# One matmul and eight row transfers in place of eight matmuls and two copies for the shift of a cross attention

### Which function is being tuned?

```python
q = (dst @ Wq.T).reshape(B, T_q, H, D_K)      # dst = layernorm(x)
k = (src @ Wk.T).reshape(B, T_k, H, D_K)      # src = context
v = (src @ Wv.T).reshape(B, T_k, H, D_K)
scores = jnp.einsum('bqhd,bkhd->bhqk', q, k)
scores = scores + bias[None]                  # relative position
scores = jnp.where(mask, scores, -1000000000.0)
attn = jax.nn.softmax(scores, axis=-1)
out = jnp.einsum('bhqk,bkhd->bqhd', attn, v).reshape(B, T_q, H * D_K)
x = x + out @ Wo.T
```

### What does the change do?

One matmul with `cm` (128 x 8) as the stationary side turns all eight columns into eight rows of one bank. ScalarE copies them into the staging tile `shift` (8 x 128), and SyncE moves each row to its place in `q2` by a transfer of its own, 512 bytes each. The maxima are stored in the order of the staging tile's rows. SyncE issues the eight transfers at the end of the slot in which S lies, after the key and context transfers of that slot and before those of the next. The scores wait for the eight transfers instead of the two copies. So that there is room for the tile, the reciprocal of the denominators is written into `oN` and multiplied in place, and `oR` goes. In the schedule S counts 0.3 once instead of 0.6 twice.

```diff
-    oR = sb("oR", [P, DM], F32)
+    shift = sb("shift", [PAIRS, P], F32R)
...
-        yield from (((j, 0, "S", i), 0.6) for i in range(2))
+        yield (j, 0, "S", 0), 0.3
...
-    SHIFT = [(0, 0, "S", i) for i in range(2)]
+    SHIFT = [(0, 0, "S", 0)]
...
             pe.wait_ge(cm_ready, j + 1)
-            for z, p in enumerate((0, 1, 4, 5) if i == 0 else (2, 3, 6, 7)):
-                mm = pe.matmul(bank(n)[:, z * P:z * P + P], cm[:, p:p + 1].to_broadcast([P, P]), s["identr"][:, :],
-                               start=True, stop=True, skip_group_check=True)
+            mm = pe.matmul(bank(n)[0:PAIRS, 0:P], cm[:, :], s["identr"][:, :], start=True, stop=True, skip_group_check=True)
...
             pe.wait_ge(ql_ready, b + 1)
-            pe.wait_ge(shift_out, 2 * b + 2)
+            pe.wait_ge(shift_in, 128 * (b + 1))
...
         elif kind == "S":
-            row = slice(64 - 64 * i, 65 - 64 * i)
-            if i == 0:
-                act.wait_ge(ql_ready, j + 1)
-            act.activation(q2[row, par, i:HG:2, :], bank(n)[row, :].rearrange("p (a f) -> p a f", a=2), ACT.Copy)\
-               .then_inc(shift_out, 1)
+            if j:
+                act.wait_ge(shift_in, 128 * j)
+            act.activation(shift[:, :], bank(n)[0:PAIRS, 0:P], ACT.Copy).then_inc(shift_staged, 1)
...
-                                   mx[:, par, i, c:c + 1]).then_inc(maxed, 1)
+                                   mx[:, par, PAIR_ROW[i], c:c + 1]).then_inc(maxed, 1)
...
-            v.reciprocal(oR[:, :], bank(n)[:, 0:DM]).then_inc(r_out, 1)
-            v.wait_ge(r_out, j + 1)
+            rows = oN[:, :, par * TQ:par * TQ + TQ]
             if j >= 2 and j % 2 == 0:
                 v.wait_ge(work_full, place[(j - 1, 0, "Y", 0)] + 1)
-            v.tensor_tensor(oN[:, :, par * TQ:par * TQ + TQ], oT[:, :].rearrange("p (g q) -> p g q", g=HG),
-                            oR[:, :].rearrange("p (g q) -> p g q", g=HG), ALU.mult).then_inc(o_norm, 1)
+            v.reciprocal(rows, bank(n)[:, 0:DM].rearrange("p (g q) -> p g q", g=HG)).then_inc(r_out, 1)
+            v.wait_ge(r_out, j + 1)
+            v.tensor_tensor(rows, oT[:, :].rearrange("p (g q) -> p g q", g=HG), rows, ALU.mult).then_inc(o_norm, 1)
...
+    PAIR_ROW = [4 * (p // 2 % 2) + 2 * (p // 4) + p % 2 for p in range(PAIRS)]
+
+    def sp_shift(sp, j):
+
+        sp.wait_ge(ql_ready, j + 1)
+        sp.wait_ge(shift_staged, j + 1)
+        for p in range(PAIRS):
+            row = slice(64, 65) if p // 2 % 2 == 0 else slice(0, 1)
+            sp.dma_start(q2[row, j % 2, p // 2, p % 2 * P:p % 2 * P + P].bitcast(F32),
+                         shift[PAIR_ROW[p]:PAIR_ROW[p] + 1, :].bitcast(F32)).then_inc(shift_in, 16)
...
             for x in splits(g):
                 if x + 1 < B * NC:
                     sp_chunk(sp, x + 1)
+            for use in slots[g]:
+                if use[2] == "S":
+                    sp_shift(sp, use[0])
```

More of the change, by code:

```diff
@@ L160, in cross_attention @@
     k_hi, k_lo, v_out, maxed = sem("k_hi"), sem("k_lo"), sem("v_out"), sem("maxed")
-    shift_out, r_out, y_out = sem("shift_out"), sem("r_out"), sem("y_out")
+    shift_staged, shift_in, r_out, y_out = sem("shift_staged"), sem("shift_in"), sem("r_out"), sem("y_out")
     mneg_ready, near_ready = sem("mneg_ready"), sem("near_ready")
@@ L225, in bank_read @@
         i = count[use]
-        return {"K": (k_lo, 2 * i + 2), "V": (v_out, i + 1), "A": (maxed, i + 1), "S": (shift_out, i + 1),
+        return {"K": (k_lo, 2 * i + 2), "V": (v_out, i + 1), "A": (maxed, i + 1), "S": (shift_staged, i + 1),
                 "D": (r_out, i + 1), "Y": (y_out, i + 1)}[use[2]]
@@ L512, in dve_use @@
             v.tensor_tensor_reduce(bank(n)[:, 0:w], bank(n)[:, 0:w], bias, 1.0, -3e38, ALU.add, ALU.max,
-                                   mx[:, par, i, c:c + 1]).then_inc(maxed, 1)
+                                   mx[:, par, PAIR_ROW[i], c:c + 1]).then_inc(maxed, 1)
             if c == NC - 1 and i == PAIRS - 1:
                 v.wait_ge(maxed, 8 * NC * (j + 1))
-                at_least(v, shift_out, 2 * j)
+                at_least(v, shift_staged, j)
                 v.tensor_reduce(cm[:, :], mx[:, par, :, :], AX.X, ALU.max, negate=True).then_inc(cm_ready, 1)
```

### What does the profiler show before the change?

One profiled execution on the slowest core, in us unless ns is written; L12 is line 12 of the kernel. 1 busy time (PEld: TensorE's weight loads), 2 busy tenths in 40 slices (PEclk: granted clock), 3 DMA queues, 4 the chain that ended last, 5 costly groups with the idle time before them and its releaser, 6 DMA issues.

```text
span 1326.0 us, 35964 instructions
## 1 busy us (share of the span) xinstructions
PE 1280.7 (97%) x14430; PEld 1107.6 (84%) x14430; DVE 969.7 (73%) x2499; ACT 823.0 (62%) x1549; POOL 639.5 (48%) x507
## 2 busy tenths in 40 slices
PE   9699999999999999999999999979999999999997
PEld 8488988988988898898898887768788888888885
DVE  7766677677676667757767754779888888888888
ACT  6267767767767767777777676756544444444443
POOL 4553333442443434333344213643376777777764
PEclk9899999999999999999999999999999999999999
DMA  5243233223223323323322235100101101110000
GB/s 171 60 120 79 68 79 86 75 65 85 77 71 92 76 72 85 79 68 80 86 73 66 68 76 168 67 1 1 64 1 64 65 22 43 65 64 1 1 1 32
DMA packets 72101, 86.73 MB, mean 65 GB/s; under 512 B 19600, under 2 KB 59264, under 8 KB 70656
## 3 DMA queue, kind: packets, MB, share of 16 engines
q1 hardware_dynamic: 71568, 84.31, 23.4%
q10 hardware_dynamic: 368, 0.14, 0.0%
HBM read 55.04 MB, written 3.15 MB: 44 GB/s over the span
## 4 chain that ended last, share of the span: by engine, by line
PE 79%; DVE 9%; issue 5%; POOL 4%; ACT 3%; POOLq 0%; ACTq 0%; DVEq 0%
PE ps L1865 12%; PE ps L1832 11%; PE ps L372 11%; PE ps L381 8%; PE ps L438 8%; PE ps L387 7%; PE ps L423 7%; PE ps L424 6%; DVE kHL L503 3%; POOL f_acc L1691 1%; ACT kHL L463 1%; PE ps L394 1%; DVE ps L512 1%; PE ps L1844 1%; PE ps L404 1%
## 5 line engine op out<-in xcount | busy, mean ns | idle before, releaser
L491 ACT ACTIVATE pT<-ps,mcols 128x512 f32<-128x512 f32 (+1 forms) x416 | 309.1, 775 | 96.6 <-PE ps L424 55.9
L557 POOL TENSOR_TENSOR cL<-ctx,cH 128x1024 fp32r<-128x1024 f32 (+2 forms) x63 | 120.6, 1914 | 425.9 <-ACT cH L450 425.9
L503 DVE TENSOR_TENSOR kHL<-ps,kHL 64x512 fp32r<-64x512 f32 (+2 forms) x256 | 146.7, 573 | 176.2 <-ACT kHL L463 171.6
L512 DVE CUSTOM_DVE_ANT_0 ps<-ps,mneg 128x512 f32<-128x512 f32 (+1 forms) x384 | 231.7, 650 | 34.9 <-PE ps L387 32.4
L423 PE MATMUL ps<-qh,kHL 128*128 128x256 f32 (+1 forms) x832 | 220.1, 287 | 0.1
L424 PE MATMUL ps<-q,k 128*128 128x256 f32 (+1 forms) x832 | 215.4, 282 | 0.0
L387 PE MATMUL ps<-kHL,qh 128*128 128x512 f32 (+2 forms) x512 | 176.0, 375 | 9.2 <-issue 3.7
L1737 ACT ACTIVATE f_part<-ps,f_gate 128x256 f32<-128x256 f32 x256 | 107.4, 471 | 110.9 <-PE ps L1865 99.1
L1757 DVE SCALAR_TENSOR_TENSOR f_vh<-ps,f_gate,f_vh 128x128 f32<-128x128 f32 x448 | 157.3, 351 | 20.5
L1691 POOL TENSOR_TENSOR f_acc<-f_acc,f_part 128x512 f32<-128x512 f32 x128 | 165.5, 1293 | 13.8 <-ACT f_part L1737 13.7
L463 ACT ACTIVATE kHL<-ps 64x512 fp32r<-64x512 f32 (+2 forms) x256 | 127.5, 498 | 57.4 <-PE ps L372 52.9
(11 more groups left out here) (214 smaller groups left out, 2852.9 us busy)
## 6 DMA issues: line engine op xcount, KB each, us to landing
k<-kHL SPq DMA_DIRECT2D x192, 128.0 KB, 2.4
ctx<-in_ctxT SPq DMA_DIRECT2D x32, 512.0 KB, 4.5
vraw<-in_vw SPq DMA_DIRECT2D x8, 1024.0 KB, 5.2
oraw<-in_ow SPq DMA_DIRECT2D x8, 1024.0 KB, 7.8
ctx<-in_ctxT SPq DMA_DIRECT2D x16, 321.0 KB, 3.4
ctx<-in_ctxT SPq DMA_DIRECT2D x16, 256.0 KB, 3.7
m<-in_mask SPq DMA_DIRECT2D x16, 200.1 KB, 4.4
qkw<-in_qkT SPq DMA_DIRECT2D x1, 2048.0 KB, 7.7
```

The lines of the kernel that those rows point to most:

```text
L491: act.activation(pT[0:kw, g % PTR, c], psS[0:kw, u % 3, :], ACT.Exp, bias=s["mcols"][0:kw, 1, t, b:b + 1], scale=s["mcols"][0:kw, 0, t, b: ...
L503: v.tensor_tensor(kHL[par][other, 2 * i + g, k0:k0 + w], bank(n)[rows, 0:w], kHL[par][rows, 2 * i + g, k0:k0 + w].bitcast(F32), ALU.subtra ...
L512: v.tensor_tensor_reduce(bank(n)[:, 0:w], bank(n)[:, 0:w], bias, 1.0, -3e38, ALU.add, ALU.max, mx[:, par, i, c:c + 1]).then_inc(maxed, 1)
```

### How fast was the old version?

| | before |
|---|---|
| median of three runs | 1330.42 us (1326.41 to 1333.34) |
| profiled execution, its own time | 1327.74 us |
| its span | 1326.0 us |
| TensorE matmul, busy | 1280.7 us, 97% |
| VectorE, busy | 969.7 us, 73% |
| ScalarE, busy | 823.0 us, 62% |
| GpSimd, busy | 639.5 us, 48% |
| PE, share of the chain that ended last | 79% |
| TensorE in the stretch 160 to 800 us (cross attention) | 633.22 of 640 us |
| granted clock in that stretch | 1.00 |

### Faster or slower?

Slower: a run takes 6.5% more time than it did.

The changed kernel takes 1414.99 us, the median of four runs (1411.84 to 1419.03), against 1330.62 us before in the same comparison: a ratio of 1.065 (95% interval 1.061 to 1.069), 84 us slower.

The account below looks back on a forecast made before the run. The prediction took TensorE to bound the kernel and summed 1330 - 14 (matmuls saved) + 22 (standstills) + 4 (start) = 1342 us. It put the likeliest time at 1338 us, range 1318 to 1352 us.

Parts of the forecast that it names:

- The direction: Whole kernel: slower by over 0.5%, chance 0.52; within 0.5%, 0.28; faster by over 0.5%, 0.2.
- the mechanism of the late keys: Batch boundary: row transfers on SyncE precede the next batch's first key transfers, so keys land at 166.9 and TensorE stands.
- Saved on TensorE: Shift of each batch: one matmul replaces eight taking 1.09 us, saving about 0.9 us, 14 us over 16 batches.
- Issue of the eight rows: SyncE, before the next batch's first keys: about 0.62 us per transfer, from near 158.9 until about 163.9.
- The hope that a transfer of 512 bytes is issued faster: Row transfers on SyncE: a transfer of one row may be issued a little faster; one reason for 1338 us.
- Standstill at a boundary: Scores at each of 15 batch boundaries: TensorE stands for about 1.5 us awaiting keys, plus 22 us.
- other waits would shrink: TensorE's standstills: part is taken up by other waits that shrink; one reason for 1338 us as likeliest.
- The start: First batch, once: the last four query stores go after the row issues, delaying the first exponential, plus 4 us.
- The strongest way to the other side: Batch boundaries: rows issued and landing so much sooner that keys are in time, about 1320 us; faster by over 0.5%: 0.2.

### Why was the prediction wrong?

The change made the kernel 84 us slower (1330.62 to 1414.99 us) because eight row transfers hold SyncE's queue for 4.99 us ahead of the next batch's first keys, and TensorE stands 50.7 us in all for those keys. With the rows behind the keys, in four transfers instead of eight, and nothing else altered, the kernel took 1346.76 us: 68 us of the loss gone. The forecast was 1338 us, in a range of 1318 to 1352 us. The direction and the mechanism of the late keys held. The standstill was sized too small, and two costs were left out: the slow clock behind it, and the new order of the pieces.

- Saved on TensorE, forecast 0.9 us a batch and 14 us in all: held in the main. With late keys and moved pieces both undone, TensorE was busy 11.1 us less than before (1269.6 for 1280.7), and the kernel took 1319.02 us against 1327.85 of before in the same comparison, 8.8 us less.
- Issue of the eight rows, forecast about 0.62 us each, 5.0 us together: held, 4.99 us. The hope that a transfer of 512 bytes is issued faster fell. The Trainium skill, DMA: Bandwidth & Descriptors, "Issuing engines are not separate DMA queues", calls the sequencer's time to start a transfer usually small relative to the transfer. The trace agrees for one transfer, 0.62 us of issue against 2.4 us from issue to landing. Eight issues one after another are twice the landing, and that is what counted here.
- Standstill at a boundary, forecast 1.5 us and 22 us in all: this is the step that failed by size. It was 3.1 us at the batch boundary near 180 us, 3.4 on average and 50.7 in all. The forecast's own times, keys landed at 166.9 and scores due at 165.2, are 1.7 us apart and not 1.5. At that boundary the second key transfer landed 3.1 us behind its issue and not 2.4, and TensorE had less other work between the shift and the scores: 6.6 us (171.21 to 177.83) where the forecast had 7.0. With the pieces of work put back in their old order alone, the standstill was 2.7 us on average, 41.1 in all.
- What follows a standstill was left out. After 3 us without a matmul the granted clock fell to 1.2 GHz, with a mean of 0.55 over the 3.7 us that followed. Over the whole kernel TensorE was busy for 1296.6 us, and for 1269.2 us with the same matmuls in the same order and no late keys: 27 us, or 1.8 us a boundary. The forecast went the other way and took something off, on the ground that other waits would shrink. Standstill and slow clock together are near 5 us a boundary where 1.5 were forecast.
- The order of the pieces was left out too. The change gives the shift 0.3 in the schedule in place of 1.2, and since the schedule works by running shares, maxima, keys and values of every batch moved. Giving it 1.2 again, with nothing else altered, took 27.7 us off, and the same 27.7 us where no key was late. Forecast for this: 0. In the changed kernel the order shows as 14.4 us in which TensorE waited for the column maxima, and as 9.6 of the 50.7 us for the keys. Where no key was late, 13.0 us were that the last maxima of a batch came behind the value matmuls: with these alone put ahead again the time fell from 1346.76 to 1333.75 us. The other 14.7 us go with another wait: TensorE stood about 1.3 us in each batch for the low parts of the keys, ahead of a matmul of the maxima, 15.7 us more in all than with the old order. No run moved that piece alone.
- A multiply of VectorE took 2.05 us instead of 0.75 in the new order. It ends 0.3 us behind a GpSimd operation in both kernels, and works in place at 0.74 us when the order is that of before, so the edit to its operands isn't what made it longer. The Trainium skill, SBUF — State Buffer, "Who interferes with whom", says that a two-input VectorE operation with both inputs in SBUF contends with GpSimd's reads. The trace agrees, with 2.05 us beside a GpSimd operation and 0.42 us without one. TensorE waited 0.15 us in the 5 us behind the multiply, so it is not where the order's cost lies.
- The start, forecast 4 us: the first exponential came 5.8 us later (80.67 for 74.90), behind query stores that were issued behind the rows.

The loss adds up on TensorE. In the profiled executions the span grew by 87.0 us (1326.0 to 1413.0). Of this 71.1 us are idle time: 50.7 for late keys, 14.4 for the column maxima, 4.2 for the first batch's rows, and 1.8 for the rest. The other 15.9 us are busy time, 27 us more for the slow clock and 11 us less for the matmuls saved.

The strongest way to the other side that the forecast named was 1320 us if rows were issued so fast that the keys were in time. The rows were not issued faster. That the kernel takes 1319.02 us with the keys in time by other edits and the old order is near that number in part by luck, as the saving was 11 us and not 14, and the first exponential came 0.6 us later than before instead of 4.

### What carries over to other kernels?

Count transfers on a queue by the number of issues, at their place in program order: here 4 KB in eight pieces delayed the next 128 KB by 5 us, and the same bytes in four pieces by half of that. When a queue's work comes late for a bounding engine, price the standstill and the slower clock behind it, here 3.4 us and 1.8 us a time. And where a schedule places work by weights, treat a changed weight as a change of its own: list which pieces move before pricing the rest.

### What did the runs show of the hardware?

- The issue of a transfer on SyncE takes 0.6 us whether it moves 512 bytes (0.59 median of 128) or 128 KB (0.60 median in the kernel before), and four transfers of two rows took 2.50 us against 4.99 for eight of one.
- After about 3 us without a matmul TensorE ran at a mean granted clock of 0.55 for 3.7 us, matmuls of 256 columns following each other at 0.21 us instead of 0.12, before the clock was back.
- A multiply of VectorE over 128x256, from SBUF to SBUF, took 0.42 us alone and 2.05 us where a GpSimd operation of 2.39 us had begun 0.6 us before it; it ended 0.28 us behind it.
